# Graph convolutions on one core: who makes the destination one-hots, and where the segment mean stands in the program

**Profiler page.** One profiled execution on the slowest core, in us unless ns is written; L12 is line 12 of the kernel. 1 busy time (PEld: TensorE's weight loads), 2 busy tenths in 40 slices (PEclk: granted clock), 3 DMA queues, 4 the chain that ended last, 5 costly groups with the idle time before them and its releaser, 6 DMA issues.

```text
span 4133.2 us, 104667 instructions
## 1 busy us (share of the span) xinstructions
PE 3490.8 (84%) x29279; PEld 2953.1 (71%) x29280; DVE 3285.2 (79%) x6447; ACT 2937.3 (71%) x4368; POOL 2696.7 (65%) x2653
## 2 busy tenths in 40 slices
PE   1569999999999699999999967778868988789886
PEld 1448888888888477777777757777757777678775
DVE  7769999999999688888888878888877765577655
ACT  1239999999999599999999930000017888888887
POOL 2547777777776577777777747776626655366553
PEclk9999999999999799999999988777769998899988
DMA  5112111111111311111111111111103222122221
GB/s 62 37 21 25 24 25 24 24 25 24 25 24 23 23 30 30 30 29 30 31 30 31 30 21 31 29 29 26 26 8 49 47 39 37 26 49 46 39 38 24
DMA packets 282518, 126.21 MB, mean 31 GB/s; under 512 B 178158, under 2 KB 257202, under 8 KB 282486
## 3 DMA queue, kind: packets, MB, share of 16 engines
q1 hardware_dynamic: 200950, 97.56, 10.1%
q0 software_dynamic: 81536, 28.26, 8.0%
HBM read 123.81 MB, written 1.78 MB: 30 GB/s over the span
## 4 chain that ended last, share of the span: by engine, by line
PE 26%; issue 21%; POOL 17%; DVE 13%; ACT 11%; ACTq 6%; DVEq 3%; DMA 2%; SPq 1%; POOLq 0%
POOL gb L452 16%; PE ps L706 10%; PE ps L722 10%; ACT rest L585 9%; ACTq L585 2%; ACTq L280 2%; PE ps L712 2%; PE ps L619 2%; DVE oht L1266 2%; DVE oh L989 2%; DVE rest L1005 1%; ACTq L578 1%; PE ps L824 1%; DVE xt L1091 1%; ACT v L571 1%
## 5 line engine op out<-in xcount | busy, mean ns | idle before, releaser
L452 POOL DMA_INDIRECT gb<-table,idx x1568 | 1617.2, 1031 | 555.0 <-issue 450.1
L442 POOL DMA_INDIRECT gb<-table,idx x980 | 984.6, 1005 | 710.3 <-issue 432.2
L706 PE MATMUL ps<-big,oh 128*128 128x290 f32 (+1 forms) x7840 | 1264.0, 308 | 1.7 <-DVE big L1131 1.7
L706 PEld LDWEIGHTS ps<-big,oh 128*128 128x128 f32 x7840 | 1069.7, 191 | 124.5 <-DVE big L1131 2.2
L722 PE MATMUL ps<-w,ht 128*128 128x320 f32 x3136 | 1007.7, 444 | 103.7 <-DVE xt L1091 102.1
L532 ACT ACTIVATE oh<-iota_f,src_n 128x640 fp32r<-128x640 f32 x1372 | 1024.5, 815 | 0.0
L535 ACT ACTIVATE oh<-oh,ones 128x2560 fp32r<-128x2560 f32 (+1 forms) x392 | 849.6, 2167 | 12.8
L722 PEld LDWEIGHTS ps<-w,ht 128*128 128x128 f32 x3136 | 556.9, 191 | 365.3 <-DVE xt L1091 173.6
L1091 DVE TENSOR_TENSOR xt<-ps,gb 128x640 f32<-128x640 f32 x784 | 643.8, 821 | 91.1 <-PE ps L722 27.2
L585 ACT ACTIVATE rest<-rest,dst_f x1952 | 595.9, 387 | 116.7 <-issue 96.1
L824 PE MATMUL ps<-tabb,oht 128*128 128x240 bf16 x4900 | 593.9, 283 | 35.6 <-DVE oht L1334 13.4
(11 more groups left out here) (225 smaller groups left out, 2672.6 us busy)
## 6 DMA issues: line engine op xcount, KB each, us to landing
gb<-table,idx POOLq DMA_INDIRECT x2548, 2.4
eat<-in_eat SPq DMA_DIRECT2D x196, 192.0 KB, 2.4
eat<-vtab SPq DMA_DIRECT2D x196, 160.0 KB
eat<-vtab SPq DMA_DIRECT2D x49, 256.0 KB
rest<-in_edge_attr SPq DMA_DIRECT2D x98, 64.0 KB, 1.8
idx<-in_src SPq DMA_DIRECT2D x245, 4.0 KB
idx<-in_dst SPq DMA_DIRECT2D x196, 4.0 KB, 1.6
ea<-in_edge_attr SPq DMA_DIRECT2D x1, 784.0 KB, 19.5
```

The costliest lines, as they stand in the source:

```text
L442: nc.gpsimd.indirect_dma_start(out=(gb if p == 2 else gr)[:, b, t, 0:tabw[p]], out_offset=None, in_=tabs[p], in_offset=bass.IndirectOffset ...
L452: nc.gpsimd.indirect_dma_start(out=gb[:, b, t, 0:tabw[p]], out_offset=None, in_=tabs[p], in_offset=bass.IndirectOffsetOnAxis(ap=idx[:, b, ...
L706: mm = nc.tensor.matmul(out, oh5[:, b, t, c * P:(c + 1) * P], big[:, b, t, 0:W], start=False, stop=False, skip_group_check=True)
```

**Timings so far.**

- median of three runs: 4139.42 us
- the profiled execution: 4135.05 us
- its span in the profile: 4133.2 us
- PE busy: 3490.8 us (84%)
- PE loading weights: 2953.1 us (71%)
- DVE busy: 3285.2 us (79%)
- ACT busy: 2937.3 us (71%)
- POOL busy: 2696.7 us (65%)

**Reference program.**

```python
# L0: mean of the edges' 16 attributes over dst
m = segment_sum(edge_attr_16, dst) / max(count(dst), 1)
# L1: two message layers; node rows are gathered by dst, summed over src;
#     rhat is the edge's direction
rhat = edge_vec / (norm(edge_vec) + 1e-12)
w    = relu(edge_attr_48 @ w1 + b1) @ w2 + b2
msg  = einsum(x[dst], w, rhat);  out = segment_mean(msg, src)
# L2: edge network, gathered by src, averaged over dst
msg  = einsum(v[src], (edge_attr_2 @ W_enet + b_enet));  agg = segment_mean(msg, dst)
# L3: two graph convolutions with self loops, gathered by src (row), summed over dst (col)
deg  = count(dst) + 1;  dinv = deg ** -0.5
h    = tanh(segment_sum(dinv[row] * (x @ W1)[row], col) * dinv + b1)
y    = segment_sum(dinv[row] * (h @ W2)[row], col) * dinv + b2
```

**Patch.** Two parts.

**Destination one-hots of the convolutions.** ACT makes those of the first 5 tiles of a block (`OA`), its Relu runs over 5 tiles. The other 3 are made by DVE with one comparison of `dst_f` and `iota_h` in a new `window_onehots`, behind `select_rows`; the window word is loaded ahead of `select_rows`. PE waits for a second semaphore, `od_ready`, before it scatters a block.

**The segment mean first.** The source tables, `ht`, `pid_c` and the edge directions move behind the node work that follows the mean, ahead of the first layer of L1. The row table and its store to `vtab` move behind the table of layer l = 0. The loads of `ea16` move from SP's queue to ACT's, with a prefetch of three pairs. The wait of PE and ACT for the parameters comes later.

```diff
+OA = 5
...
-        row_f = ht[0:NSUP, 0, :]
-        row_h = ht[0:NSUP, 1, :]
+        row_f = xtf[0:NSUP, 0:SUP]
+        row_h = xtf[0:NSUP, SUP:2 * SUP]
...
-            sp.wait_ge(s_rowv, 1)
-            sp.dma_start(vtab, row_v).then_inc(s_vtab, 16)
...
-            with sp.Fori(0, PAIRS // R) as i:
-                for r in range(R):
-                    load_pair(i, r)
-            load_pair(PAIRS // R, 0)
...
                 store_table(p)
+                if p == 1:
+                    sp.wait_ge(s_rowv, 1)
+                    sp.dma_start(vtab, row_v).then_inc(s_vtab, 16)
...
-            root(rn_root, rn[:, :, :].rearrange("p s t -> p (s t)"))
+            def load_pair(i, r):
+                act.wait_ge(ea_lo, i * R + r + 1)
+                act.sem_inc(s_turn, 1)
+                for b in range(2):
+                    nc.scalar.dma_start(ea16[:, r, b, :, :].rearrange("p t f -> p (t f)"),
+                                        e16[bass.ds(i * 2 * R + 2 * r + b, 1), :, :].rearrange("o p f -> p (o f)")).then_inc(ea_in[r], 16)
...
+            for r in range(R - 1):
+                load_pair(0, r)
             high_part(0, 0, 1)
-            with act.Fori(0, PAIRS // R) as i:
+            with act.Fori(0, PAIRS // R - 1) as i:
                 for r in range(R):
                     high_part(i * R + (r + 1), (r + 1) % R, i + (1 if r + 1 < R else 2))
                     mid_part(i * R + r, r)
+                    if r == 0:
+                        load_pair(i, R - 1)
+                    else:
+                        load_pair(i + 1, r - 1)
...
-                        for t in range(T):
+                        for t in range(OA):
...
-                        act.wait_ge(of_abs[p], (off + c) * T + T)
+                        act.wait_ge(of_abs[p], (off + c) * OA + OA)
                         act.sem_inc(s_turn, 1)
-                        oh = oh_f[:, bass.ds(turn, 1), :, :].rearrange("p o t n -> p (o t n)")
+                        oh = oh_f[:, bass.ds(turn, 1), 0:OA, :].rearrange("p o t n -> p (o t n)")
...
                         pe.wait_ge(of_ready[p], off + c + 1)
+                        pe.wait_ge(od_ready[p], off + c + 1)
...
+                def window_onehots(s, bounds):
+                    lo, hi, off = bounds
+                    with dve.Fori(lo, hi) as c:
+                        c = nc.s_assert_within(c, 0, NB - 1, skip_runtime_bounds_check_because="a block index out of the window table")
+                        turn = dve.snap((off + c) & (R - 1), min_val=0, max_val=R - 1)
+                        dve.wait_ge(of_used[p], off + c + 1)
+                        oh = oh_f[:, bass.ds(turn, 1), OA:T, :].rearrange("p o t n -> p (o t) n")
+                        V.tensor_tensor(oh, bc(one_sup(dst_f, s)[:, OA:T], P), repeat(iota_h[:, bass.ds(c * P, P)], 1, T - OA),
+                                        ALU.is_equal).then_inc(od_ready[p], 1)
+
                 def step(i, r, more):
                     s = i * R + r
                     if more:
                         tile_onehots(p, s + 2, r % 2, i * 2 + (r // 2 + 2), False)
                     if more or r == 0:
+                        bounds = load_window(dve, s + 1)
                         select_rows(s + 1, 1 - r % 2)
-
+                        window_onehots(s + 1, bounds)
```

More of the change, by code:

```diff
@@ L223, in build @@
         of_used = {p: sem(f"of_used{p}") for p in (3, 4)}
+        od_ready = {p: sem(f"od_ready{p}") for p in (3, 4)}
         row_used = [sem(f"row_used{p}") for p in range(2)]
@@ L517, in _ @@
                     mid_part(i * R + r, r)
+                    if r == 0:
+                        load_pair(i, R - 1)
+                    else:
+                        load_pair(i + 1, r - 1)
+            for r in range(R):
+                high_part(PAIRS - R + r, (r + 1) % R, PAIRS // R + (r + 1) // R)
+                mid_part(PAIRS - R - 1 + r, r)
+                if r == 0:
+                    load_pair(PAIRS // R - 1, R - 1)
+                elif r == 1:
+                    load_pair(PAIRS // R, 0)
             mid_part(PAIRS - 1, 0)
-            act.wait_ge(s_par, 16 * 21)
             node_root()
             node_root()
+            root(rn_root, rn[:, :, :].rearrange("p s t -> p (s t)"))
+            act.wait_ge(s_par, 16 * 21)
             for l in range(2):
@@ L684, in _ @@
             nc.tensor.matmul(ps[:, 6, 0:32], zeros[:, 0:P], zeros[:, 0:32], start=True, stop=True).then_inc(s_accd, 1)
+            pe.wait_ge(s_par, 16 * 21)
             for l in range(2):
@@ L879, in bc @@
                 return repeat(ap, len(ap.shape), n)
-            roots = [2]
+            roots = [1]
             def square_root(v, root, tmp, k):
@@ L1061, in _ @@
             V.tensor_scalar(r1[:, :], a0[:, :, D], 1.0, None, ALU.add).then_inc(s_sqi, 1)
[L1062 removed]
+            square_root(r1[:, :], r1_root[:, :], r1_t[:, :], 1)
             link(V.reciprocal(dinv[:, :], r1_root[:, :]))
@@ L1073, in _ @@
             dve.sem_inc(s_node, 1)
+            dve.wait_ge(s_src, 16)
+            link(V.tensor_copy(src_f[:, :, :], src_i[:, :, :]))
+            link(V.tensor_scalar(src_h[:, :, :], src_f[:, :, :], float(CW), None, ALU.is_ge))
+            for k in range(2, NH):
+                link(V.scalar_tensor_tensor(out=src_h[:, :, :], in0=src_f[:, :, :], scalar=float(k * CW),
+                                            in1=src_h[:, :, :], op0=ALU.is_ge, op1=ALU.add))
+            link(V.scalar_tensor_tensor(out=src_v[:, :, :], in0=src_h[:, :, :], scalar=-float(CW),
+                                        in1=src_f[:, :, :], op0=ALU.mult, op1=ALU.add))
+            link(V.tensor_scalar(src_n[:, :, :], src_v[:, :, :], -1.0, None, ALU.mult))
+            link(V.memset(ht[:, :, :], 1.0))
+            link(V.tensor_scalar(pid_c[:, :], iota_f[:, 0:NC], float(P), pid_f[:, 0:1], ALU.mult, ALU.add))
+            dve.wait_ge(s_idx0, 32)
+            rv = rhat[:, :, :, :].rearrange("p s t c -> p (s t) c")
+            rnf = rn[:, :, :].rearrange("p s t -> p (s t)")
+            rq = rsq.rearrange("p (n c) -> p n c", c=3)
+            link(V.tensor_tensor(rq, rv, rv, ALU.mult))
+            V.tensor_reduce(rnf, rq, AX.X, ALU.add).then_inc(s_sqi, 1)
+            square_root(rnf, rn_root, rn_t, 3)
+            link(V.tensor_scalar(rnf, rn_root, 1e-12, None, ALU.add))
+            link(V.reciprocal(rnf, rnf))
+            link(V.tensor_tensor(rv, rv, bc(rnf, 3), ALU.mult))
+            roots[0] += 1
             for l in range(2):
@@ L1211, in _ @@
                     dve.sem_inc(s_node, 1)
+                    dve.wait_ge(s_row, 16)
+                    link(V.tensor_copy(row_f, row_i))
+                    link(V.tensor_scalar(row_h, row_f, float(CW), None, ALU.is_ge))
+                    for k in range(2, NH):
+                        link(V.scalar_tensor_tensor(out=row_h, in0=row_f, scalar=float(k * CW), in1=row_h,
+                                                    op0=ALU.is_ge, op1=ALU.add))
+                    V.scalar_tensor_tensor(out=row_v, in0=row_h, scalar=-float(CW), in1=row_f,
+                                           op0=ALU.mult, op1=ALU.add).then_inc(s_rowv, 1)
                 else:
```

41 lines of the change are left out of this document (3 added, 38 removed).

**Effect.** Change in run time: -1.3%.

The changed kernel takes 4084.65 us (median of 4 runs, 4083.82 to 4086.57) against 4139.66 (4 runs, 4136.7 to 4142.38) on the same chip: ratio 0.9872, 95% interval 0.986 to 0.9883. It is faster by 55 us where I had said 165, and it lies outside my range (3942 to 4050). The profiled execution took 4083.82 us with a span of 4082.0, 51.2 less than the span before.

A forecast was written before the change was run, and what follows sets the result against it. ACT was taken to bound the convolutions' later, two-block part, PE level early; 139 us from both convolutions plus 26 from the start gave 165, from 4135.05 to 3970, or 3974 on the median's scale; own range 3955 to 3995, 8-in-10 range 3942 to 4050.

The forecast's parts named there:

- One-block steps 4.0 us: Convolutions: a one-block step stays at PE's 3.99 us, taken as 4.0, with DVE and ACT under that.
- A second block 1.25 us on PE: Convolutions: a second block costs PE 1.42 us less the idle product (0.18), 1.25, making a two-block step 5.25 us.
- Rivals 1, 2 and 5: Convolutions: 1 DVE sequencer half shows, 4026 us, 0.22; 2 POOL pays port, 4002, 0.10; 5 DVE bounds, slower, 4212, 0.05.
- what I allowed: Convolutions, DVE: the new product follows right behind L1346 (old numbering) with a gap of under 0.3 us.
- the 0.3 that I took: Convolutions, POOL: 0.3 us of delay for each us of DVE's new product, so 0.14 us a step.
- rival 1: Convolutions: half of DVE's load and loop entry show, one-block steps 4.3 us, two-block 5.4; 4026 us, chance 0.22.
- ACT 275 busy us, DVE +56, POOL under the bound: Both convolutions: ACT falls to some 275 busy us, DVE rises by 56, POOL's 3.9 us step stays under PE's 4.0.
- The mean's pairs keep their pace: Segment mean: all 49 pairs keep their pace, since DVE, which paces them, has the same work.
- 3 us for loads: Start: first pairs' loads travel beside SP's large loads, 3 us taken off the gain, bounds 0 and 15.
- 30.6 us of moved work, 12.55 hidden, 18 show: Start: 30.6 us of DVE work put behind the table copy; the 12.55 us wait hides part, 18.0 us show.
- 47 us earlier: Start: the mean's first one-hots come at 24.5 instead of 71.55 us, 47 us earlier.
- Row table between the layers for nothing: Between the layers: the 7 us row table goes under DVE's 22.43 us of idle time and costs nothing.

The follow-up runs named there:

- the paddings: Changed kernel with 25 one-column memsets on DVE ahead of its wait for dst, before the segment mean's loop: 4074.41 us, ratio 0.9848.

**Why the prediction was wrong.**

- **"One-block steps 4.0 us": wrong, and the first main error.** 3.99 us was one step of the earlier trace rows; the mean of the 144 was 4.32 before and is 4.31 now. 88 of the 144 take 4.0 to 4.2 us, 34 take 4.3 to 4.6 (about one in four, as often as the outer loops turn), and 22 take 4.7 or more, as many as there are gathers of over 3 us. Taking work off ACT changed their mean by 0.01 us, and made those without a slow gather 0.08 us longer, so ACT did not set it. 144 x 0.31 = 45 us of the sum did not exist, some 8 of them in the 88 usual steps, 16 in the 34 and 20 in the 22: I compared an ideal with a measured stretch, when a mean over all steps of the trace of before stood open.
- **"A second block 1.25 us on PE": wrong, the other main error.** I added up PE's products and left out its loop turn, 1.0 us, which lay in ACT's shadow. The second scatter comes 2.16 us behind the first; a two-block step is 6.37 instead of 5.25: 46 x 1.12 = 52 us. The rows that show it were in the trace of before (0.86 us at 3195.08), and I had charged just such turns to ACT and DVE.
- The two make 97 of the 110 us that are missing. 471 us a stretch is 422 + 49.
- **Rivals 1, 2 and 5**: no. The gap behind L1358 is 0.23 to 0.36 us in most steps that have one, up to 0.06 over what I allowed; with 0.14 us more of product nothing moved. In the two convolutions POOL is busy 279 and 282 us (277 before) with 67 us of new product beside it in each, so the product costs it 0.04 to 0.08 us for each us, not the 0.3 that I took. The prediction told only half of the Trainium skill, SBUF — State Buffer, section Who interferes with whom. The section also says that such a product takes only the read side of the shared ports, while making descriptors needs the write side, which it calls inferred. By the half that I told all 67 us could show on POOL, by the other none; the 2 to 5 us in these rows are near the other. The time is rival 1's size and more, but by PE, which none of my rivals had as the bound at its mean pace.
- **ACT 275 busy us, DVE +56, POOL under the bound**: 284 and 283, +51, right. ACT has 306.8 us of waiting: right in kind. The clock rose from 0.92 to 0.95: right.
- **"The mean's pairs keep their pace": wrong.** 16.7 us: 10.7 of it from the loop's place (+14.1 at the last pair, +3.4 with the paddings), 2.6 in the first pair and 3.4 in the next nine. These 6 I put down to late loads: they are nearly gone where the mean starts late (first pair 2.1 us, +0.8 and +1.3 at the tenth with slots 0 and 56), but how much each load has of them is not shown. I had taken off 3 us for loads, with 15 as bound; the place I did not know of.
- **"30.6 us of moved work, 12.55 hidden, 18 show", "47 us earlier"**: 31.1 us from 227.74 to 258.88, and 46.8. 46.8 - 16.7 - 18.5 = 11.6 us at the first edge product, to the tenth what the trace has. **Row table between the layers for nothing**: right, DVE's wait there fell from 22.43 to 16.02 us with the row table in it.
- Of the 11.6 us 11.2 are left at the first convolution.
- **Two readings of the prediction, without weight**: three gathers at 1.24 us are 3.72 us, not 3.75; and the 4.03 us a block is the stretch over its 122 blocks, of which ACT is busy 3.46.

**What to carry to other kernels.**

Price a step by the mean over all its instances in the trace, sorted by kind, and not by the tightest one; and before work is taken off the engine that bounds, add up the next engine's step with its sequencer's part, loop turns above all, since they hide in the wait that goes away. A gap that has the same length every time, and a releaser that finished long before, points at the waiting engine itself; change only its instructions to test that. And before two traces are told apart by 1 or 2 us of a stage, look how far traces of kernels with the same stage differ: here 189.5 to 192.5 us. When code is moved out from ahead of a short, paced loop, the loop's place moves too: test a few paddings in an idle spot before the rest of the change is judged.

**What had not been expected of the hardware.**

- The same DVE loop costs some 0.26 us more per pair (10.2 us over the last 39) in one place of the instruction stream than in five others; 12 instructions ahead of it took 10.5 us off a stretch of 191.
- Putting that loop at a given slot of a block of instructions cost 6.82 us (slot 0) and 6.62 us (slot 56) once, at the branch into it.
- A 64 KB load was waited for 8.48 us when the directions and loads of 784 and 200 KB were issued beside it; three pairs of small loads issued ahead were no cover.
- PE's turn of a loop around 18 products with register addresses costs 1.0 us of idle time, 0.76 without jump and address arithmetic, though the step as a whole gained nothing from moving the arithmetic.
